# Five expert tiles woven into the last batch's round, and the second norm's root moved from GpSimd to ScalarE and VectorE

### What is the reference?

```python
h = _layernorm(x) * (1 + ca) + sa
x = x + ga * attn(h, Wq, bq, Wk, bk, Wv, bv, Wo, bo)      # local (32) + between segments
h = _layernorm(x) * (1 + cb) + sb                         # the second norm: 1/sqrt(var + 1e-5)
gate = softmax(h @ gate_w + gate_b); top_g, top_i = top_k(gate, 2)
e_out = relu(h @ w1[e] + b1[e]) @ w2[e] + b2[e]           # D=128, H=512, E=8
x = x + gb * sum_k(top_g[k] * e_out[top_i[k]])
```

### Which lines change?

The second norm's reciprocal root leaves GpSimd. ScalarE computes exp(-0.5 ln v), at the head of each gated round, with a table set loaded by hand at the start, and VectorE refines it with one Newton step in `negative_means`. In the last round TensorE does the first product of tile 0 ahead of the scores, `second(0)`, and tiles 2 and 3 before the ranks of the last batch, which move behind the first product of tile 3. ScalarE's order in that round is rearranged to suit; the relu of tile 2 goes to VectorE, ahead of the last batch's places, and that of tile 3 to ScalarE; that of tile 4 goes to VectorE too. The sync engine loads the tiles' row registers before it waits for the rows. Some semaphores are merged. No matmul is added.

```diff
-    ON_ACT = (0, 1, 2, 4, 6, 8)
+    ON_ACT = (0, 1, 3, 6, 8)
...
+        seed, newton = ring("seed", B, [P, TPB]), ring("newton", 2, [P, TPB])
...
+            def rows_of(j):
+
+                hi = PLANS[PLAN_OF[j]][1]
+                n = min(8, hi - j)
+                sp.reg_load(row_regs[0:n], tile_row[0:1, j:j + n])
+
             def load(j):
-                lo, hi = PLANS[PLAN_OF[j]]
-                if (j - lo) % 8 == 0:
-                    n = min(8, hi - j)
-                    sp.reg_load(row_regs[0:n], tile_row[0:1, j:j + n])
+                lo = PLANS[PLAN_OF[j]][0]
+                if j > lo and (j - lo) % 8 == 0:
+                    rows_of(j)
...
             sp.wait_ge(S["plan_ok"], 1)
+            rows_of(PLANS[0][0])
             sp.wait_ge(rows_out[0][0], 2 * half_rows)
...
                 if i >= 2:
                     send_rows(i - 2, pairs[:ahead])
-                if i <= B:
-                    rsqrt(i - 1, S["var2"], rstd2, S["rstd2_ok"])
...
         def _(act):
             act.dma_start(cT[:], c.rearrange("b d -> d b"), allow_slow_non_contiguous=True).then_inc(wmod_in, 16)
+            nc.scalar.preload_act_table_set("natural_log_exp_and_others")
...
+                if gated:
+
+                    act.wait_ge(S["var2"], b + 1)
+                    nc.scalar.activation(seed[b][:], rstd2[b][:], ACT.Ln).then_inc(S["seed_step"], 1)
+                    act.wait_ge(S["seed_step"], b + 1)
+                    nc.scalar.activation(seed[b][:], seed[b][:], ACT.Exp, scale=-0.5).then_inc(S["seed_ok"], 1)
                 if attended and i > 1:
                     segment_weights(i - 1)
                 if i == B + 1:
                     features(0)
-                    features(1)
                 if i > 2:
                     attention_features(b)
+                if i == B + 1:
+                    features(1)
+                    relu_rows(0)
+                    step(0)
+                    relu_rows(1)
+                    features(3)
                 if attended and i > 1:
                     weights(i - 1)
                 if gated:
...
                 if i == B + 1:
-                    relu_rows(0)
-                    step(0)
-                    relu_rows(1)
-                    step(1)
+                    bring_w1(3)
+                    expert_rows(0)
+                    step(2)
+                    relu_rows(3)
...
-            for j in range(2, TILES + 1):
-                if j in ON_ACT:
+            for j in range(3, TILES + 1):
+                if j in ON_ACT[3:]:
                     relu_rows(j)
                 step(j)
...
                 if i == B + 1:
                     bring(0)
+                    first(0)
                     bring(1)
...
                 if i == B + 1:
-                    first(0)
+                    first(1)
                     bring(2)
-                    first(1)
-                if gated:
+                elif gated:
                     ranks(b)
...
+            second(0)
             bring(3)
-            second(0)
             for j in range(2, TILES):
                 first(j)
+                if j == 3:
+                    ranks(B - 1)
                 if j + 2 < TILES:
                     bring(j + 2)
                 second(j - 1)
...
             def negative_means(b):
 
+                dve.wait_ge(S["seed_ok"], b + 1)
+                y, t = seed[b], newton[b % 2]
+                then(nc.vector.scalar_tensor_tensor(out=t[:], in0=y[:], scalar=-0.5, in1=y[:], op0=ALU.mult, op1=ALU.mult))
+                then(nc.vector.tensor_tensor(t[:], t[:], rstd2[b][:], ALU.mult))
+                nc.vector.scalar_tensor_tensor(out=rstd2[b][:], in0=t[:], scalar=1.5, in1=y[:], op0=ALU.add,
+                                               op1=ALU.mult).then_inc(S["rstd2_ok"], 1)
                 dve.wait_ge(S["rstd2_ok"], b + 1)
...
+                if i == B + 1:
+                    relu_step(2)
                 if gated and not rows_first:
                     rows_and_places(b, u)
...
-            relu_step(3)
+            relu_step(4)
             nc.vector.tensor_tensor(pad_row[:], cnt[2][:], region_e[0:1], ALU.add).then_inc(S["pad_ok"], 1)
             count_tiles(2)
             relu_step(5)
             place_tiles(2)
-            for j in ON_DVE[2:]:
+            inverses = []
+            for j in ON_DVE[3:]:
                 relu_step(j)
```

More of the change, by code:

```diff
@@ L187, in adaln_block @@
             "dve_step const warm ident0 ident tri_ok eneg_ok silu_step silu_ok wT_psum wT_ok wvo_psum wvo_ok mod1_psum mod2_psum mod1_ok "
-            "mod_step sel_step sel_ok rows_ok bcast_psum modB_ok wvo_b_ok vg_zero vg_bias_ok fold_in fold_psum fold_ok b2_zero "
+            "mod_step sel_ok rows_ok bcast_psum modB_ok wvo_b_ok vg_zero vg_bias_ok fold_in fold_psum fold_ok b2_zero "
             "var1 rstd1 xn_ok xT_psum hT_ok q_psum k_psum qT_ok kT_ok s_psum vg_psum vg_ok nmax_ok exp_ok "
             "sg_psum nmaxg_ok expg_ok pg_ok pT_psum pT_ok pgT_psum pgT_ok gv_psum vs_ok y_psum x2_ok "
-            "var2 rstd2_ok nmr2_ok gate_off_ok xc_ok h2_step h2_ok x2T_psum x2T_ok lg_psum lg_step lg_ok "
+            "var2 seed_step seed_ok rstd2_ok nmr2_ok gate_off_ok xc_ok h2_step h2_ok x2T_psum x2T_ok lg_psum lg_step lg_ok "
             "e8_in e8_ok picks_ok gate_ok rank_psum place_ok slot_ok copy_ok dest_ok "
             "dense_ok "
-            "plan_ok pad_ok gT_psum gT_ok inv_ok base_ok "
+            "plan_ok pad_ok gT_psum gT_ok base_ok "
             "xtT_psum xtT_ok w1_ok h_psum relu_ok out_psum y_ok relu_act picks_added sum_psum o_ok").split()
@@ L281, in _ @@
             sp.wait_ge(S["plan_ok"], 2)
+            rows_of(PLANS[1][0])
             sp.wait_ge(rows_out[1][1], half_rows)
@@ L287, in _ @@
             sp.wait_ge(S["plan_ok"], 3)
+            rows_of(PLANS[2][0])
             sp.wait_ge(rows_out[2][1], half_rows)
@@ L315, in _ @@
             nc.gpsimd.memset(power[:], -0.5).then_inc(S["const"], 1)
-            nc.gpsimd.memset(select, 0.0).then_inc(S["sel_step"], 1)
-            pool.wait_ge(S["sel_step"], 1)
+            nc.gpsimd.memset(select, 0.0).then_inc(S["ident0"], 1)
+            pool.wait_ge(S["ident0"], 4)
             nc.gpsimd.affine_select(out=select, in_=select, compare_op=ALU.not_equal, fill=1.0, base=0,
@@ L1228, in _ @@
                     b = j - 16
-                    nc.vector.reciprocal(inv_gb[:, b], modB[:, b, GB]).then_inc(S["inv_ok"], 1)
+                    inverses.append(mark(nc.vector.reciprocal(inv_gb[:, b], modB[:, b, GB])))
                 if 17 <= j < 17 + B:
                     b = j - 17
-                    dve.wait_ge(S["inv_ok"], b + 1)
+                    dve.wait_ge(S["dve_step"], inverses[b])
                     nc.vector.tensor_tensor(x2[:, b], x2[:, b], inv_gb[:, b:b + 1].broadcast_to([P, TPB, P]),
```

### What did one profiled run look like?

One profiled execution on the slowest core, in us unless ns is written; L12 is line 12 of the kernel. 1 busy time (PEld: TensorE's weight loads), 2 busy tenths in 40 slices (PEclk: granted clock), 3 DMA queues, 4 the chain that ended last, 5 costly groups with the idle time before them and its releaser, 6 DMA issues.

```text
span 164.3 us, 4268 instructions
## 1 busy us (share of the span) xinstructions
PE 146.0 (89%) x1192; PEld 133.0 (81%) x1192; DVE 110.6 (67%) x525; ACT 86.2 (52%) x236; POOL 88.0 (54%) x120
## 2 busy tenths in 40 slices
PE   6679798899786764999999999999999999999983
PEld 2348677788675652999999999999999999989972
DVE  6578679787879889854563776999566555640262
ACT  1113662868775482498787565664666656520000
POOL 6222267330777877877777777654455544562000
PEclk9969999999999955589999999999999999999999
DMA  4920799800111115115541532332111000000994
GB/s 105 272 43 2 204 314 395 306 25 4 34 36 61 38 51 130 49 49 147 147 135 52 156 113 79 113 92 68 54 59 38 18 36 25 33 30 1 321 313 131
DMA packets 20271, 17.57 MB, mean 107 GB/s; under 512 B 3779, under 2 KB 16650, under 8 KB 20250
## 3 DMA queue, kind: packets, MB, share of 16 engines
q1 hardware_dynamic: 15786, 11.64, 24.4%
q0 software_dynamic: 2272, 4.24, 7.3%
q10 hardware_dynamic: 2192, 1.45, 2.8%
HBM read 11.42 MB, written 6.34 MB: 108 GB/s over the span
## 4 chain that ended last, share of the span: by engine, by line
PE 74%; DMA 8%; DVE 7%; issue 4%; ACT 3%; SPq 2%; POOL 0%; POOLq 0%; DVEq 0%
PE BQ L724 23%; PE BV L739 11%; PE BM L739 11%; PE BQ L584 5%; DMA w_sb<-y_dram 4%; PE BS L683 3%; PE BT L715 3%; DMA xc<-in_L_attn_Wo 3%; PE BS L813 3%; PE BT L703 2%; PE BV L584 2%; PE BV L649 1%; PE BT L595 1%; DMA y_dram<-y,xt 1%; PE BT L696 1%
## 5 line engine op out<-in xcount | busy, mean ns | idle before, releaser
L1111 DVE TENSOR_SCALAR relu<-BQ,b_cols 128x128 f32<-128x128 f32 x132 | 37.3, 343 | 25.0 <-PE BQ L724 25.0
L404 POOL DMA_INDIRECT y_dram<-y,xt x39 | 38.4, 984 | 25.6 <-ACT y L484 16.3
L724 PE MATMUL BQ<-xtT,w_now 128*128 128x128 f32 x312 | 43.2, 283 | 0.1
L381 POOL DMA_INDIRECT rows_dram<-rows,slot x32 | 31.6, 988 | 16.2 <-issue 8.2
L724 PEld LDWEIGHTS BQ<-xtT,w_now 128*128 128x128 f32 x312 | 39.5, 199 | 0.5 <-issue 0.2
L464 ACT ACTIVATE w_now<-w_sb 128x512 f32 x39 | 24.7, 632 | 7.1 <-issue 7.1
L739 PE MATMUL BV<-w_sb,relu 128*128 x160 | 21.8, 279 | 0.3 <-issue 0.3
L739 PEld LDWEIGHTS BV<-w_sb,relu 128*128 128x128 f32 x160 | 19.5, 192 | 1.4 <-issue 0.9
L468 ACT ACTIVATE xtT<-BT 128x128 f32<-128x128 f32 x39 | 11.1, 285 | 17.5 <-PE BT L715 17.5
L739 PE MATMUL BM<-w_sb,relu 128*128 x152 | 20.2, 276 | 0.1
L739 PEld LDWEIGHTS BM<-w_sb,relu 128*128 128x128 f32 x152 | 18.5, 192 | 0.3 <-issue 0.3
(11 more groups left out here) (228 smaller groups left out, 250.8 us busy)
## 6 DMA issues: line engine op xcount, KB each, us to landing
xt<-rows_dram SPq DMA_DIRECT2D x39, 65.0 KB, 1.9
w_sb<-in_L_ffn_w SPq DMA_DIRECT2D x1, 2048.0 KB, 11.2
x_all<-in_L_attn_x SPq DMA_DIRECT2D x4, 256.0 KB, 5.2
w_sb<-y_dram SPq DMA_DIRECT2D x4, 256.0 KB, 5.2
w_sb<-y_dram ACTq DMA_DIRECT2D x4, 256.0 KB, 5.5
out_x<-x_all SPq DMA_DIRECT2D x8, 128.0 KB, 2.2
modB<-mod_dram SPq DMA_DIRECT2D x3, 256.0 KB, 4.0
y_dram<-y,xt POOLq DMA_INDIRECT x39, 2.3
```

Of the source, the lines that this page charges most:

```text
L381: nc.gpsimd.indirect_dma_start(rows_dram, bass.IndirectOffsetOnAxis(slot[b][:, t, k:k + 1], 0), rows[b][:, k, t], None).then_inc(rows_out[ ...
L404: nc.gpsimd.indirect_dma_start(y_dram, bass.IndirectOffsetOnAxis(xt[i][:, DEST:DEST + 1].bitcast(U32), 0), y[i][:], None, bounds_check=N * ...
L724: mm = nc.tensor.matmul(FG[u][:, k * P:(k + 1) * P], w1_now[u][:, k * P:(k + 1) * P], xtT[u][:], start=True, stop=True)
L1111: ins = nc.vector.tensor_scalar(relu[u][:, k], FG[u][:, k * P:(k + 1) * P], b1_e[:, k:k + 1], 0.0, ALU.add, ALU.max)
```

### What were the times without the change?

| quantity | value |
|---|---|
| time, median of 3 runs | 166.58 us (166.01 to 167.46) |
| the profiled execution's own time | 167.28 us |
| its span | 164.3 us |
| TensorE busy | 146.0 us (89%) |
| VectorE busy | 110.6 us (67%) |
| ScalarE busy | 86.2 us (52%) |
| GpSimd busy | 88.0 us (54%) |
| mean granted TensorE clock | 0.948 |

### What was predicted before the run?

VectorE and ScalarE were taken to set the pace through the last batch, TensorE being full from 76 us. The sum was 166.6 + 1.1 (later attention) + 1.9 (last round) = 169.6 us, range 167.2 to 172.0.

### Faster or slower?

Run time went up by 2.3%.

The changed kernel takes 170.02 us (median of 6 runs, 169.37 to 170.69) against 166.37 us before (165.5 to 167.46): a ratio of 1.0229, 95% interval 1.0191 to 1.0267. The profiled execution took 170.69 us, its span is 168.6 us, and the mean granted clock fell from 0.948 to 0.919.

The account below looks back on a forecast made before the run.

Parts of the forecast that it names:

- Only a shift of the tiles' beginning moves the end: From 76 us on: TensorE is full, so only a shift of when the tiles begin moves the end.
- Taking the power off GpSimd frees its queue but not the path: GpSimd's power, 1.04 us a batch, ended before its readers came, so removing it frees only the queue.
- The copies behind the logarithm slip, and 0.5 us of that shows: Batch 2's round: three ScalarE copies slip about 1.7 us, scores 1.9 us; VectorE's tile plan hides all but about 0.5 us.
- Three Newton operations, 0.6 us in the chain: Batch 2's round: three operations of about 0.2 us each in VectorE's chain ahead of the routing, 0.6 us.
- Attention of the last batch starts 1.1 us late: Ahead of the last round: slipped copies and Newton operations together start the last batch's attention about 1.1 us late.
- ScalarE's normalising activations hold up tile 3, 1.9 us: Last round: four activations, 1.65 us, before tile 3's weight copy; its product from 74.83 to about 77 us, 1.9 us more.
- The earlier tiles bring the higher clock back sooner: Last round, strongest opposite case: ScalarE keeps up, waits before 72 us are filled, about 165 us; no separate chance given.

Follow-up runs that it names:

- the weave alone: Changed kernel with the second norm's root back as GpSimd's power, the new order of tiles and ranks kept: 169.01 us, ratio 1.0097 to the kernel before.

### Why was the prediction right, and where its steps missed?

The prediction was 169.6 us and the time is 170.02 us, 3.65 us above the 166.37 us of before. The direction and the size held, but not every term stood as written, and that the sum came this near is in part luck. The kernel with the changed root and the last scores put back ahead of tile 0's product has a profile with the same stretches of low clock as the kernel before. In it the last batch's attention starts 0.34 us late (59.70 against 59.36 us) and the last round is 1.76 us longer (14.99 against 13.23 us): 2.1 us, where the prediction had 1.1 and 1.9, together 3.0. The rest of the 3.65 us fits more time at low clock, which the prediction did not count: the six executions of the changed kernel had mean clocks of 0.908 to 0.928, those of the kernel before 0.914 to 0.949 in the sets of the experiments.

**The main cause.** Two parts of the change each make the kernel slower, and their losses add up. The second norm's new root alone costs 1.3% (168.74 us, ratio 1.0066 to 1.0193), most of it through the Newton step on VectorE: with logarithm and exponential kept and the Newton step left out the kernel is level with the one before (167.18 us, ratio 0.9982 to 1.0074). The new order of the last round alone costs 1.0% (169.01 us, ratio 1.0048 to 1.0146): it puts tile products into a stretch of low clock, where tile 0's second product took 1.83 us in place of 1.06, and it puts tile 3's weight copy behind ScalarE's four normalising activations, where TensorE waits 0.70 us for it. Both parts act ahead of a stage in which TensorE is full, so the delays reach the end. The clock is a large part of the changed kernel's time: with products of zeros in its waits and nothing else altered, the clock was 1.00 through the last round, that round took 12.11 us in place of 14.81, and the kernel 166.65 us. How much of the loss against the kernel before is the clock's stays open, as the same zeros did not keep the kernel before at full clock (low from 73.2 to 76.6 us, 167.44 us).

**"Only a shift of the tiles' beginning moves the end."** It held: from 80 to 110 us TensorE is busy 29.23 of 30 us, and tile 2's second product, 4.07 us later in the profile (79.97 against 75.90), answers to a span 4.3 us longer.

**"Taking the power off GpSimd frees its queue but not the path."** It held: without the power and without the Newton step the time is that of before.

**"The copies behind the logarithm slip, and 0.5 us of that shows."** This term was mis-sized. The copies slipped, by 1.35 us with the root alone and no Newton step, and TensorE waited 1.49 us for the scores. VectorE was at its tile plan until the same moment as before (56.55 against 56.60 us), so nothing of it showed there. In the last round some 0.3 us showed (13.52 us without the Newton step, 13.23 before): there ScalarE's copy of tile 0's rows stands behind the logarithm, and TensorE waited 0.91 us for it in place of 0.46. ScalarE's two activations took 0.20 us each. The Trainium skill, "ScalarE activation tables: per-element evaluation and per-set limits", section "What a function is on this engine", says that two functions in one set need no switch and that a load costs 1283 ns; the trace agrees, with a single load of 1.28 us at the start of the kernel and 0.24 us from the logarithm's start to the exponential's.

**"Three Newton operations, 0.6 us in the chain."** The duration held in batch 2's round: 0.59 us. The term counted it once, though the last round has a Newton step of its own, ahead of the normalising activations and the relus behind them: that round took 14.05 us with the Newton step and 13.52 us without, at mean clocks of 0.71 and 0.70. So the profiles show about 1.1 us. The ratios, 1.0129 against 1.0028, say some 1.7 us; their intervals just touch, so this size is loose. The four executions with the Newton step all had mean clocks of 0.908 to 0.919, and ten of the twelve without it 0.925 or more; whether the step brings that about was not settled.

**"Attention of the last batch starts 1.1 us late."** The profiles show 2.49 us (61.85 against 59.36). Of that, 0.98 us were lost before the attention of batch 2, less than the 1.16 us by which a longer low stretch had put the first batch's scores back, and 0.92 us in that attention, which ran at low clock (2.05 against 1.13 us). The kernel before with zeros, whose zeros all come later, reached that attention at 49.69 us and took 2.05 us for it too, so neither loss needs the change. What is left is the Newton step, 0.59 us. The prediction took TensorE's clock of before as given in every stage but the last.

**"ScalarE's normalising activations hold up tile 3, 1.9 us."** The size was near: the last round grew by 1.58 us. The step that was to make it is real, but in the changed kernel it was only a part. There tile 3's product began 0.09 us after the product before it had ended and 0.06 us after its weight copy, so that TensorE and ScalarE were late together. The round was long because TensorE worked at a mean clock of 0.60 in place of 0.69; it idled less than before, 0.99 against 1.32 us. The weave had moved tile products forward into the stretch of low clock, where tile 0's second product took 1.91 us in place of 1.06. With only the weight copy moved ahead of the activations the round took 14.24 us at the same mean clock, and the kernel 169.13 us, a likely part of the loss whose interval (1.0074 to 1.0233) overlaps that of the whole change. Where TensorE was at full clock by then, tile 3's product waited 0.70 us for its weight copy: with the weave alone, with zeros in the changed kernel's waits, and with the last scores back ahead of tile 0's product. How the weave's 1.0% divides between ScalarE's order and the clock stays open.

**"The earlier tiles bring the higher clock back sooner."** The strongest way to the other side went the other way. The clock rose about 9.4 us after tile 0's product had begun (from 67.36 to 76.8 us), and 7.3 us after it with the weave alone (from 64.55 to 71.8 us), where it rose about 3.3 us after it before (from 67.46 to 70.8 us). In the changed kernel TensorE did the scores between the first two tiles' products. With the scores back ahead of both, the clock rose at 70.8 us again in the profiled execution, which took 168.21 us; the median stayed at 169.99 us.

### What carries over to other kernels?

A small operation counts by the chain that it joins: two activations at the head of ScalarE's order showed nothing in a round where VectorE's longer plan hid them and some 0.3 us in one where it did not, and three operations of 0.16 us in VectorE's own chain showed 0.5 to 0.6 us in each of two rounds. Count such a chain in every round that has it. A wait that the profile shows ahead of a full stage is worth filling only if the engines that feed the filling can keep up at TensorE's full clock; at half clock they seemed to here, because the slow products hid a wait of 0.70 us. To learn how much of a loss is the clock, put idle products into the waits of both kernels, see whether the time comes back, and check that both then run at full clock and that the idle products do not themselves stand ahead of the work: eight of them took 3.00 to 3.37 us here.

### What did the runs show of the hardware that was not expected?

Executions of one and the same kernel differ in the granted clock. Of the kernel before, those with a mean clock of 0.948 took 166.07 to 167.14 us and those with 0.916 or 0.917 took 167.06 to 167.69 us, in one set of runs. The profiles show one place where this begins: in the first rounds, where the changed and the old kernel do the same on TensorE, the clock was low from 9.4 to 12.8 us in the old kernel's profile and from 8.6 to 15.4 us in the changed one's, which put the first batch's scores 1.16 us later (17.71 against 16.55). So 4.3 us between two spans overstate a difference of 3.65 us in the medians. The Trainium skill, "TensorE: Matmul & The Clock Gate", section "Part 1: The HAM clock gate", says that how much of a kernel's start runs at the low level differs from run to run; these profiles agree, and show the two levels, 0.50 and 1.00 of 2.4 GHz. The kernel before with zeros, which does the same as the kernel before up to 50 us, has its first low stretch from 8.4 to 15.2 us.

The low stretch around 50 us goes with the longer stretch at the start. Of nine profiles, four have the clock low until 14.4 to 15.4 us at the start: those of the changed kernel, of the changed kernel with the weight copy moved, of the kernel with the root alone, and of the kernel before with zeros, which has the old root and the old order. In the other five it is low until 13.2 us at the latest, or not at all there. The four, and no others, have a low stretch that begins between 48.6 and 49.6 us.
